# A vision-transformer layer on eight cores: the value projection in three rounded passes, and one product earlier in the router

## The chip, the cores and the metric

The kernel runs on the 8 cores of one Trainium2 chip. Each core handles 4 of the 32 images, runs the same program and exchanges nothing with the others. The metric is the device time of the slowest core in microseconds (us), as a median over several executions.

The names of the engines in the profile are PE (TensorE, matmuls; PEld is its loading of weights), DVE (VectorE), ACT (ScalarE), POOL (GpSimd) and SP (SyncE, which here only issues DMAs).

## The reference, cut to what matters

```
h  = patches(x) @ W_proj + b                     # 64 patches an image, 192 wide
h  = concat([cls, h])                            # 65 tokens an image
a  = layernorm(h)
q, k, v = a @ W_Q + b_Q, a @ W_K + b_K, a @ W_V + b_V     # 12 heads of 64
z  = softmax(mask(q k^T / 8)) v ;  h = h + z @ W_O + b_O
n  = layernorm(h)
router: sigmoid scores of 8 experts, best 2 of 4 groups, best 2 experts, weights cw
h  = h + sum_e cw_e * (silu(n w1_e) * (n w3_e)) w2_e + shared expert
```

All inputs and outputs are float32. The value projection is `a @ W_V`: 192 inputs, 768 outputs.

## The kernel before, in words

A core's 256 patch tokens are two tiles of 128 rows (t = 0, 1). The class token is the same for all images on entry, so it is kept apart as one column. The 192 inputs of a product are cut into 128 (suffix `_a`) and 64 (suffix `_d`). In the `_d` part two products of 64 rows each stand in the upper and lower half of TensorE's rows and run beside each other.

Every engine has its own list of work, written out by hand, and works it off strictly in order; a semaphore wait holds back everything behind it on that engine. No planner is involved.

**DMA.** SP issues all loads of weights, first the pixels, then the query and key weights, `wv` (line 202), `wo`, the FFN weights `wffn` (three groups) and `w2`.

**Attention.** The normalised tokens less the class token are `xs_a` and `xs_d` (DVE, `shifted_tokens`, lines 832 and 835). `values_a(t)` multiplies `xs_a` with `wv` in two float32 matmuls of 384 columns (line 401), `values_d(t)` does the same for the 64-row parts (line 408). A float32 matmul stands in the trace as two passes. Between them lie the scores and the turned probabilities. `attend(t)` makes z, `project(t)` multiplies with `wo` (line 502). DVE makes the softmax (`shift`, `probabilities`; the last step writes `pn`, line 854, from two operands in SBUF).

**The class token's row.** POOL multiplies `wo` with the class values and adds up the result (`osum`, lines 263 to 275). PE spreads it with a matmul (line 509). DVE adds it to the rows (lines 871 and 873), takes mean and variance of the class row (lines 798 to 802), POOL takes the power -0.5 (`inverse_deviation`, line 229), and DVE normalises it into `c_xn2` (lines 807 and 808). Only then does DVE's list come to `keep_h1(0)` (line 879) and, inside it, to its half of `z` for tile 1 (line 861), for which `project(1)` on PE waits.

**Rounded parts.** Units 2 to 7 of the FFN already use three passes in float32r, a rounded format: hi·hi, hi·lo and lo·hi, where hi is the rounded operand and lo the rest. POOL splits the weights of experts 3 to 5 (`w_hi`, `w_lo`, lines 280 to 283: a cast and a subtraction for each of three parts) after `osum` and ahead of the class row's `inverse_deviation` (line 284). ACT and DVE split those of experts 6 to 8.

**Router and FFN.** DVE runs the router in 16 small dependent steps (`route`); the products of FFN units 0 and 1 are put between two of them. `hidden_a(n)` on PE waits for `f_prod` of unit n-3, since it writes the same banks. After the units, PE, DVE and POOL finish together: `down` and `add_down` for the patches; for the class token POOL makes the row sum `ysum`, `class_down` spreads it (line 591) and DVE writes `c_out` (line 999) ahead of its last two additions.

Of the kernel before, what the change touches and what calls it, by code (L numbers as in the profile page):

```python
# [5 lines left out]
F32 = mybir.dt.float32  # L6
F32R = mybir.dt.float32r
BF16 = mybir.dt.bfloat16
ALU = mybir.AluOpType
# [3 lines left out]
P = 128  # L13
# [7 lines left out]
def vit_tower(nc, first, second, rows, rows_b, w_qk0_a, w_qk0_d, w_qk1, w_v, w_o, w_ffn, w_2, out):  # L21
# [7 lines left out]
    DR = D - P  # L29
# [7 lines left out]
    NT = 2  # L37
# [3 lines left out]
    HF = HH * P  # L41
# [5 lines left out]
    with ExitStack() as ctx:  # L47
        def sb(name, shape, dt=F32):
            return ctx.enter_context(nc.sbuf_tensor(name, shape, dt))

        def sem(name):
            return ctx.enter_context(nc.semaphore(name))
# [4 lines left out]
        def bank(n):  # L57
            return pair[n // 2][:, n % 2, :]
# [13 lines left out]
        wv = sb("wv", [P, 3 * HF])  # L72
        wo = sb("wo", [P, HP, D])
        wffn = sb("wffn", [P, NE // EG, 3 * EG * P])
        w2 = sb("w2", [P, NE, D])

        w_hi, w_lo = (sb(n, [P, 2, 3 * EG * P], F32R) for n in ("w_hi", "w_lo"))
        xa_hi, xa_lo, xd_hi, xd_lo = (sb(n, [P, TC + 1], F32R) for n in ("xa_hi", "xa_lo", "xd_hi", "xd_lo"))


# [11 lines left out]
        xs_a, xs_d = (sb(n, [P, NT, P]) for n in ("xs_a", "xs_d"))  # L92
# [42 lines left out]
        d_ffn = [sem(f"d_ffn{n}") for n in range(3)]  # L135
        d_brow, cst_zero, brow_zero, cst_set, cvrow_kept, cv_turned = (sem(n) for n in (
            "d_brow", "cst_zero", "brow_zero", "cst_set", "cvrow_kept", "cv_turned"))
        d_rows, d_v, d_o, d_w2, d_bo, stored = (sem(n) for n in ("d_rows", "d_v", "d_o", "d_w2", "d_bo", "stored"))
# [3 lines left out]
        tok_done, h0_kept, xn1_done, x1_turned, x1_act, x1_dve = (sem(n) for n in (  # L142
            "tok_done", "h0_kept", "xn1_done", "x1_turned", "x1_act", "x1_dve"))
# [6 lines left out]
            "s_done", "s_max", "s_shifted", "s_exp", "s_sum", "p_done", "p_turned", "pt_kept"))  # L150
        z_done, z_act, z_dve, wo_done, xn2_done, x2_turned, x2_act, x2_dve, cxb_done = (sem(n) for n in (
            "z_done", "z_act", "z_dve", "wo_done", "xn2_done", "x2_turned", "x2_act", "x2_dve", "cxb_done"))
        w_split, w_hi_set, x2_hi, x2_lo, x2_pad = (sem(n) for n in ("w_split", "w_hi_set", "x2_hi", "x2_lo", "x2_pad"))
        gate_done, gate_exp, gate_step = (sem(n) for n in ("gate_done", "gate_exp", "gate_step"))
        f_done, f_silu, f_prod, hidc_set, yc_rows, ysum_done, y_done, y_added, yc_done, yc_kept = (sem(n) for n in (
# [11 lines left out]
        W_PARTS = [slice(m * EG * P, (m + 1) * EG * P) for m in range(3)]  # L167
# [51 lines left out]
        def _(pool):  # L219
# [7 lines left out]
            def inverse_deviation(var, done, value):  # L227
                pool.wait_ge(done, value)
                nc.gpsimd.tensor_tensor(var, var, power[0:var.shape[0], :], ALU.pow).then_inc(done, 1)  # L229
# [13 lines left out]
            for h in range(2):  # L243
                m = mask[h * NQ:(h + 1) * NQ, :].rearrange("p (j c) -> p j c", c=NK)[:, :, 0:NQ]
# [11 lines left out]
                                    ).then_inc(consts, 1)  # L256

            pool.wait_ge(cv_kept, 1)  # L260
            pool.wait_ge(d_o, 16)
# [15 lines left out]
            nc.gpsimd.memset(x2_a[:, TC:TC + 1], 0.0)  # L277
            nc.gpsimd.memset(x2_d[:, TC:TC + 1], 0.0).then_inc(x2_pad, 1)
            pool.wait_ge(d_ffn[1], 16)
            for c in W_PARTS:  # L280
                step(nc.gpsimd.tensor_copy(w_hi[:, 0, c], wffn[:, 1, c]))
                ins = nc.gpsimd.tensor_tensor(w_lo[:, 0, c], wffn[:, 1, c], w_hi[:, 0, c].bitcast(F32), ALU.subtract)
            ins.then_inc(w_split, 1)
            inverse_deviation(c_mv[:, 1, 1:2], c_step, 9)
            inverse_deviation(mv2[:, 0, 1:2], ln2[0], 4)
            inverse_deviation(mv2[:, 1, 1:2], ln2[1], 4)
            pool.wait_ge(x2_act, 1)
# [44 lines left out]
        def _(pe):  # L332
# [63 lines left out]
            def values_a(t):  # L396
                b = (4, 6)[t]
                pe.wait_ge(q_kept, t + 3)
                pe.wait_ge(k_kept, t + 3)
                for half in range(2):  # L400
                    pe.matmul(bank(b + half)[:, 0:HF], xs_a[:, t, :], wv[:, half * HF:(half + 1) * HF],  # L401
                              start=True, stop=False, skip_group_check=True)

            def values_d(t):
                b = (4, 6)[t]
                for half in range(2):
                    rows = slice(half * DR, (half + 1) * DR)
                    mm = pe.matmul(bank(b + half)[:, 0:HF], xs_d[rows, t, :], wv[rows, 2 * HF:3 * HF],  # L408
                                   start=False, stop=True, skip_group_check=True)
                mm.then_inc(v_done, 1)  # L410

            def class_values():
# [189 lines left out]
            for part in range(2):  # L602
                mm = pe.transpose(bank(7)[:, part * IMG:(part + 1) * IMG], c_xn1[:, part * P:(part + 1) * P],
                                  ident[0:IMG, 0:IMG])
# [70 lines left out]
        def _(act):  # L675
# [38 lines left out]
            def keep_p(u):  # L714
                act.wait_ge(p_turned, u + 1)
                nc.scalar.copy(pt[:, u].rearrange("p j c -> p (j c)"), bank(u % 2)[:, 0:HF]).then_inc(pt_kept, 1)

            def keep_z(n):
                act.wait_ge(z_done, n + 1)
                t, j, b = Z_PARTS[n]  # L720
                nc.scalar.copy(z[:, j, t, 0:NQ],
                               bank(b)[:, j.start * NQ:j.stop * NQ].rearrange("p (j c) -> p j c", c=NQ)
                               ).then_inc(z_act, 1)
# [39 lines left out]
            keep_v(1, 1)  # L763
            keep_p(2)
            keep_p(3)
            keep_z(1)
            keep_z(2)
            act.wait_ge(d_ffn[2], 16)
            for c in W_PARTS:
                ins = nc.scalar.copy(w_hi[:, 1, c], wffn[:, 2, c])  # L770
# [22 lines left out]
        def _(dve):  # L793
# [94 lines left out]
            def route(between):  # L888
                done = [0]

                def step(ins):
                    ins.then_inc(gate_step, 1)
                    done[0] += 1
                    if done[0] in between:
                        between[done[0]]()
                    dve.wait_ge(gate_step, done[0])

                def ranks(val, n, dst):
                    cmp = g_cmp[:, :, 0:n, 0:n]
                    step(nc.vector.tensor_tensor(cmp, val.unsqueeze(2).to_broadcast([P, NG, n, n]),  # L900
                                                 val.unsqueeze(3).to_broadcast([P, NG, n, n]), ALU.subtract))
                    step(nc.vector.tensor_tensor(
                        cmp, cmp, least[:, 0:n, 0:n].unsqueeze(1).to_broadcast([P, NG, n, n]), ALU.is_ge))
                    step(nc.vector.tensor_reduce(dst, cmp, AX_X, ALU.add))

                pairs = g_s[:].rearrange("p t (a b) -> p t a b", b=2)
                best = g_best[:, :, 0:NR]
                step(nc.vector.tensor_scalar(g_sc[:], g_t[:], 1.0, None, ALU.add))
                step(nc.vector.reciprocal(g_sc[:], g_sc[:]))
                step(nc.vector.tensor_tensor(g_s[:], g_sc[:], gbias.unsqueeze(1).to_broadcast([P, NG, NR]), ALU.add))  # L910
                step(nc.vector.tensor_tensor(g_gs[:], pairs[:, :, :, 0], pairs[:, :, :, 1], ALU.add))
                ranks(g_gs[:], NGRP, g_rank[:, :, 0:NGRP])
                step(nc.vector.tensor_scalar(g_gs[:], g_rank[:, :, 0:NGRP], 1.5, -HUGE, ALU.is_gt, ALU.mult))
                step(nc.vector.tensor_tensor(pairs, pairs, g_gs[:].unsqueeze(3).to_broadcast([P, NG, NGRP, 2]),
                                             ALU.add))
                ranks(g_s[:], NR, g_rank[:])
                step(nc.vector.scalar_tensor_tensor(out=best, in0=g_rank[:], scalar=1.5, in1=g_sc[:],
                                                    op0=ALU.is_lt, op1=ALU.mult))
                step(nc.vector.tensor_reduce(g_sum[:], g_best[:], AX_X, ALU.add))
                step(nc.vector.reciprocal(g_sum[:], g_sum[:]))  # L920
                total = g_sum[:].unsqueeze(2).to_broadcast([P, NG, NR])
                step(nc.vector.tensor_tensor(g_w[:], best, total, ALU.mult))
                assert done[0] == NGS, done[0]

            def product(n):
                c0, count, x0, width, b = FFN[n]
                dve.wait_ge(f_silu, n + 1)
                nc.vector.tensor_tensor(hid[:, c0:c0 + count, x0:x0 + width],  # L928
                                        bank(b + 1)[:, 0:count * width].rearrange("p (e c) -> p e c", c=width),
                                        silu[:, n % 3, 0:count * width].rearrange("p (e c) -> p e c", c=width),  # L930
                                        ALU.mult).then_inc(f_prod, 1)
# [51 lines left out]
            keep_x2_d(0)  # L983
            normalise(1, h1[:, 1, :], xn2, mv2, ln2, 5, xn2_done)
            keep_x2_d(1)
            dve.wait_ge(w_hi_set, 1)
            dve.wait_ge(w_split, 1)
            for c in W_PARTS:
                ins = nc.vector.tensor_tensor(w_lo[:, 1, c], wffn[:, 2, c], w_hi[:, 1, c].bitcast(F32), ALU.subtract)  # L989
            ins.then_inc(w_split, 1)  # L990
            dve.wait_ge(consts, 3)
            dve.wait_ge(gate_exp, 1)
            route({8: lambda: product(0), 15: lambda: product(1)})
            for n in range(2, 8):
                product(n)
            for c in range(NE):
# [86 lines left out]
```

## Time and profile before

| | before |
|---|---|
| median of 3 executions | 63.99 us (63.83 to 64.47) |
| profiled execution, its own time | 64.38 us |
| span of the slowest core in it (core 2) | 62.5 us |
| spans of all cores in it | 61.3 to 62.5 us |
| busy on core 2: PE, DVE, POOL, ACT | 56.4, 37.6, 28.8, 24.8 us |
| granted clock of TensorE | 0.994 to 1.000 |

A span runs from the first to the last instruction of a core; the device time is 1.9 us longer than the longest span in this execution. Busy shares are means over stages with different limits. Times of matmuls overlap, since they are pipelined: what a matmul costs in a row of like ones is the distance between two starts.

### The profile page before, as it was taken

What the parts mean: (1) busy time and instruction counts of PE and PEld (TensorE: products, weight loads), DVE (VectorE), ACT (ScalarE), POOL (GpSimd) and SP (SyncE); (2) the same over time, 40 slices, a digit from 0 to 9 for tenths busy, and PEclk for the clock granted to TensorE, in tenths of its full rate; (3) what the DMA queues carried; (4) which work ended last, traced back from release to release, by engine and by line L of the source; (5) the groups of instructions that cost most, each with busy time, mean ns of one, the idle gap of its engine ahead of it and who ended that gap; (6) DMA issues with size and microseconds to landing.
All of it is one profiled execution on the core that took longest, in us unless ns stands there. A gap on an engine that the chain in (4) does not pass through costs nothing.

```text
span 62.5 us, 1570 instructions; the slowest of 8 cores (61.3 to 62.5 us)
## 1 busy us (share of the span) xinstructions
PE 56.4 (90%) x597; PEld 46.2 (74%) x597; DVE 37.6 (60%) x114; ACT 24.8 (40%) x70; POOL 28.8 (46%) x65
## 2 busy tenths in 40 slices
PE   5999929879999999999999999899999999999920
PEld 1349327768988988756559888789999899999900
DVE  0044104365226856949998574769998902999950
ACT  0700002040959276856658083133935105455000
POOL 5408200324000599989995312248201389838300
PEclk9999999999999999999999999999999999999999
DMA  0599899999999994000000000000000000000003
GB/s 0 131 282 87 210 302 282 282 321 321 321 321 338 311 400 187 33 0 0 0 10 0 0 5 0 0 0 16 0 0 5 0 0 0 0 10 0 0 19 109
DMA packets 2332, 6.73 MB, mean 108 GB/s; under 512 B 266, under 2 KB 916, under 8 KB 2324
## 3 DMA queue, kind: packets, MB, share of 16 engines
q1 hardware_dynamic: 2312, 6.62, 34.8%
q8 instruction: 5, 0.08, 0.6%
q10 hardware_dynamic: 12, 0.00, 0.2%
q14 instruction: 3, 0.02, 0.1%
HBM read 6.42 MB, written 0.20 MB: 106 GB/s over the span
## 4 chain that ended last, share of the span: by engine, by line
PE 49%; DVE 20%; DMA 12%; issue 7%; SPq 4%; ACT 1%; POOL 1%; DVEq 1%
DMA pix<-second 12%; PE pair L502 7%; PE pair L390 5%; PE pair L371 5%; PE pair L401 4%; PE pair L379 4%; PE pair L354 4%; DVE y_out L942 4%; DVE hid L928 4%; SPq L193 4%; DVE w_lo L989 3%; PE pair L485 3%; PE pair L408 3%; PE pair L456 2%; PE pair L341 2%
## 5 line engine op out<-in xcount | busy, mean ns | idle before, releaser
L229 POOL TENSOR_TENSOR mv<-mv,power 128x1 f32<-128x1 f32 x4 | 2.2, 558 | 10.9 <-DVE mv L818 10.9
L585 PE MATMUL pair<-w,hid 128*128 128x192 f32 x36 | 6.3, 329 | 0.0
L341 PE MATMUL pair<-pix 128*128 128x192 f32 x24 | 4.8, 335 | 1.6 <-DMA pix<-first 1.3
L341 PEld LDWEIGHTS pair<-pix 128*128 128x128 f32 x24 | 3.9, 190 | 2.8 <-DMA pix<-first 2.1
L585 PEld LDWEIGHTS pair<-w,hid 128*128 128x128 f32 x36 | 5.8, 190 | 0.1
L335 PE MATMUL pair<-const-bfloat16-1.0 128*128 128x512 bf16 x13 | 4.8, 536 | 0.8 <-PEq L1072 0.8
L942 DVE SCALAR_TENSOR_TENSOR y_out<-pair,g_w,y_out 128x192 f32<-128x192 f32 x16 | 5.4, 405 | 0.0
L694 ACT ACTIVATE q<-pair,wqk 128x128 f32<-128x128 f32 x12 | 3.5, 365 | 4.6 <-PE pair L392 4.6
L307 POOL TENSOR_TENSOR ysum<-ysum 128x192 f32<-128x192 f32 (+1 forms) x7 | 4.6, 654 | 1.4 <-ACT ysum L790 1.0
L730 ACT ACTIVATE silu<-pair 128x258 f32<-128x258 f32 (+2 forms) x8 | 3.1, 410 | 5.3 <-PE pair L563 3.6
L928 DVE TENSOR_TENSOR hid<-pair,silu 128x258 f32<-128x258 f32 (+2 forms) x8 | 3.4, 454 | 2.7 <-ACT silu L730 2.6
L502 PE MATMUL pair<-wo,z 128*128 128x192 f32 x24 | 4.3, 329 | 0.1
L502 PEld LDWEIGHTS pair<-wo,z 128*128 128x128 f32 x24 | 3.8, 190 | 0.2 <-issue 0.2
L371 PE MATMUL pair<-x_a,wqk 128*128 128x128 f32 x24 | 3.6, 286 | 0.3 <-ACT x_a L678 0.3
L542 PE MATMUL pair<-xa_hi,w_hi 128*128 128x258 f32 x12 | 3.7, 308 | 0.1
L841 DVE TENSOR_REDUCE smax<-pair 128x6 f32<-128x390 f32 x4 | 2.2, 560 | 2.5 <-PE pair L456 2.5
L390 PE MATMUL pair<-x_d,wqk 64*128 64x128 f32 x24 | 3.7, 289 | 0.0
L392 PE MATMUL pair<-xs_d,wqk 64*128 64x128 f32 x24 | 3.7, 289 | 0.0
L335 PEld LDWEIGHTS pair<-const-bfloat16-1.0 128*128 128x128 bf16 x13 | 1.5, 125 | 3.0 <-issue 2.7
L371 PEld LDWEIGHTS pair<-x_a,wqk 128*128 128x128 f32 x24 | 3.0, 191 | 0.8 <-issue 0.7
L700 ACT ACTIVATE k<-pair,wqk 128x128 f32<-128x128 f32 x12 | 3.6, 386 | 0.0
L687 ACT COPY h<-pair 128x192 f32<-128x192 f32 x2 | 0.6, 316 | 7.2 <-DVE stats L812 7.2
(158 smaller groups left out, 144.5 us busy)
## 6 DMA issues: line engine op xcount, KB each, us to landing
wffn<-w_ffn SPq DMA_DIRECT2D x3, 576.0 KB, 11.2
pix<-first SPq DMA_DIRECT2D x3, 320.0 KB, 4.1
w<-w SPq DMA_DIRECT2D x1, 864.0 KB, 13.3
wqk<-w_qk SPq DMA_DIRECT2D x1, 588.0 KB, 9.2
wv<-w_v SPq DMA_DIRECT2D x1, 576.0 KB, 7.3
wo<-w_o SPq DMA_DIRECT2D x1, 576.0 KB, 9.3
pix<-second SPq DMA_DIRECT2D x2, 192.0 KB, 7.0
wqk<-w_qk_a SPq DMA_DIRECT2D x1, 384.0 KB, 8.0
```

The costliest lines, as they stand in the source:

```text
L307: return nc.gpsimd.tensor_tensor(ysum[:, to:to + count], ysum[:, to:to + count], ysum[:, c:c + count], ALU.add)
L335: pe.matmul(dst[:, 0:columns], warm, nc.const_aps.tensor(1.0, [P, columns], BF16), start=True, stop=True)
L341: mm = pe.matmul(bank(t)[:, 0:D], x, pix0[:, c, 0:D], start=(t == 0 and c == 0), stop=(c == KC - 1))
L371: pe.matmul(bank(b)[:, j * P:(j + 1) * P], wqk[:, half, j * P:(j + 1) * P], x_a[:, t, :], start=(j == 0), stop=False, skip_group_check=True)
L390: pe.matmul(bank(b)[:, j * P:(j + 1) * P], wqk[0:DR, half, c], x_d[:, t, :], start=False, stop=True, skip_group_check=True)
L392: mm = pe.matmul(bank(b + 1)[:, j * P:(j + 1) * P], wqk[DR:P, half, c], xs_d[DR:P, t, :], start=False, stop=True, skip_group_check=True)
L502: mm = pe.matmul(bank(2 + t)[:, 0:D], z[:, j, t, :], wo[:, j, :], start=(j == 0), stop=(j == HP - 1))
L542: pe.matmul(dst, w_hi[:, g - 1, w], xa_hi[:], start=True, stop=False, skip_group_check=True)
L585: mm = pe.matmul(down_bank(c, t)[:, 0:D], hid[:, c, tile_columns(t)], w2[:, c, :], start=True, stop=True)
L700: ins = nc.scalar.activation(k[:, jj, 2 * t:2 * t + 2, 0:NQ], bank(5 + 2 * (n % 2))[:, j * P:(j + 1) * P].rearrange("p (i c) -> p i c", c=NQ),
L928: nc.vector.tensor_tensor(hid[:, c0:c0 + count, x0:x0 + width], bank(b + 1)[:, 0:count * width].rearrange("p (e c) -> p e c", c=width), si ...
L942: ins = nc.vector.scalar_tensor_tensor(out=y_out[:, t, :], in0=src, scalar=g_w[:, t, c - 1:c], in1=y_out[:, t, :], op0=ALU.mult, op1=ALU.add)
```

## The change

The value projection is computed in three float32r passes instead of one float32 product. POOL splits `wv` (three parts of 384 columns, a cast and a subtraction each) once it has landed, and then `xs_a` and `xs_d` (256 columns each). This work stands in POOL's list ahead of `osum`. Of the split of the experts' weights, POOL keeps two of three parts ahead of the class row's `inverse_deviation`; the third cast goes to ACT (after `keep_p(3)`), the third subtraction stands behind that `inverse_deviation` and ahead of the next. In the router the product of FFN unit 1 is issued after step 13 instead of step 15.

```diff
@@ gpsimd, after the constants
+            pool.wait_ge(d_v, 16)
+            for m in range(3):
+                c = slice(m * HF, (m + 1) * HF)
+                step(nc.gpsimd.tensor_copy(wv_hi[:, c], wv[:, c]))
+                ins = nc.gpsimd.tensor_tensor(wv_lo[:, c], wv[:, c], wv_hi[:, c].bitcast(F32), ALU.subtract)
+            ins.then_inc(wv_split, 1)
+            pool.wait_ge(x1_dve, 4)
+            step(nc.gpsimd.tensor_copy(xsa_hi[:], xs_a[:]))
+            nc.gpsimd.tensor_tensor(xsa_lo[:], xs_a[:], xsa_hi[:].bitcast(F32), ALU.subtract).then_inc(xs_split, 1)
+            step(nc.gpsimd.tensor_copy(xsd_hi[:], xs_d[:]))
+            nc.gpsimd.tensor_tensor(xsd_lo[:], xs_d[:], xsd_hi[:].bitcast(F32), ALU.subtract).then_inc(xs_split, 1)
             pool.wait_ge(cv_kept, 1)
...
             pool.wait_ge(d_ffn[1], 16)
-            for c in W_PARTS:
+            for c in W_PARTS[:2]:
                 step(nc.gpsimd.tensor_copy(w_hi[:, 0, c], wffn[:, 1, c]))
-                ins = nc.gpsimd.tensor_tensor(w_lo[:, 0, c], wffn[:, 1, c], w_hi[:, 0, c].bitcast(F32), ALU.subtract)
-            ins.then_inc(w_split, 1)
+                nc.gpsimd.tensor_tensor(w_lo[:, 0, c], wffn[:, 1, c], w_hi[:, 0, c].bitcast(F32), ALU.subtract)
             inverse_deviation(c_mv[:, 1, 1:2], c_step, 9)
+            pool.wait_ge(w_hi_set, 1)
+            for c in W_PARTS[2:]:
+                nc.gpsimd.tensor_tensor(w_lo[:, 0, c], wffn[:, 1, c], w_hi[:, 0, c].bitcast(F32), ALU.subtract
+                                        ).then_inc(w_split, 1)
@@ tensor
             def values_a(t):
...
+                pe.wait_ge(wv_split, 1)
+                pe.wait_ge(xs_split, 1)
                 for half in range(2):
-                    pe.matmul(bank(b + half)[:, 0:HF], xs_a[:, t, :], wv[:, half * HF:(half + 1) * HF],
-                              start=True, stop=False, skip_group_check=True)
+                    dst, c = bank(b + half)[:, 0:HF], slice(half * HF, (half + 1) * HF)
+                    pe.matmul(dst, xsa_hi[:, t, :], wv_hi[:, c], start=True, stop=False, skip_group_check=True)
+                    pe.matmul(dst, xsa_hi[:, t, :], wv_lo[:, c], start=False, stop=False, skip_group_check=True)
+                    pe.matmul(dst, xsa_lo[:, t, :], wv_hi[:, c], start=False, stop=False, skip_group_check=True)
             def values_d(t):
...
+                pe.wait_ge(xs_split, 2)
+                for xt, wt in ((xsd_hi, wv_hi), (xsd_hi, wv_lo), (xsd_lo, wv_hi)):
+                    for half in range(2):
+                        rows = slice(half * DR, (half + 1) * DR)
+                        mm = pe.matmul(bank(b + half)[:, 0:HF], xt[rows, t, :], wt[rows, 2 * HF:3 * HF],
+                                       start=False, stop=(xt is xsd_lo), skip_group_check=True)
@@ scalar, after keep_p(3)
+            act.wait_ge(d_ffn[1], 16)
+            for c in W_PARTS[2:]:
+                nc.scalar.copy(w_hi[:, 0, c], wffn[:, 1, c]).then_inc(w_hi_set, 1)
@@ vector
-            dve.wait_ge(w_hi_set, 1)
+            dve.wait_ge(w_hi_set, 2)
...
-            route({8: lambda: product(0), 15: lambda: product(1)})
+            route({8: lambda: product(0), 13: lambda: product(1)})
```

## Rows read from the trace of the kernel before

**Rows 1.** Cores: span and mean granted clock of each.
```profile
core 2: 62.5 us, clock 0.998
...
core 5: 62.2 us, clock 0.998
```

**Rows 2.** Chain that ended last, core 2, 35 to 38 us: start, length, what.
```profile
36.74 1.38 PE pair L502 x7
```

**Rows 3.** Timeline, core 2, DVE: start, length, engine, line, operation, [idle before, releaser].
```profile
35.13 0.37 DVE L807 TENSOR_SCALAR c_xn<-c_h,c_mv 4x192 f32<-4x192 f32 x1 [0.65 <-POOL c_mv L229]
...
35.65 0.34 DVE L879 TENSOR_TENSOR h<-pair,h 128x192 f32<-128x192 f32 x1
...
36.30 0.61 DVE L861 COPY z<-pair 128x192 f32<-128x192 f32 x2
```

**Rows 4.** Timeline, core 2, POOL, 20 to 38 us.
```profile
20.91 0.20 POOL L263 TENSOR_TENSOR vcol<-vcol,wqk 128x6 f32<-128x6 f32 x1 [5.93 <-ACT vcol L749]
...
28.45 0.49 POOL L281 CAST w_hi<-wffn 128x384 fp32r<-128x384 f32 x1
29.02 1.00 POOL L282 TENSOR_TENSOR w_lo<-wffn,w_hi 128x384 fp32r<-128x384 f32 x1
29.98 0.82 POOL L281 CAST w_hi<-wffn 128x384 fp32r<-128x384 f32 x1
...
34.56 0.54 POOL L229 TENSOR_TENSOR c_mv<-c_mv,power 4x1 f32<-4x1 f32 x1 [0.81 <-DVE c_mv L802]
```

**Rows 5.** Chain that ended last, core 2, 25 to 29 us: the value matmuls of tile 0.
```profile
25.71 1.49 PE pair L401 x4
...
27.75 0.85 PE pair L408 x4
```

**Rows 6.** Timeline, core 2, PE: float32r passes of 258 columns.
```profile
48.76 0.28 PE L543 MATMUL pair<-xa_lo,w_hi 128*128 128x258 f32 x1
...
48.88 0.28 PE L544 MATMUL pair<-xa_hi,w_lo 128*128 128x258 f32 x1
...
49.23 0.39 PE L542 MATMUL pair<-xa_hi,w_hi 128*128 128x258 f32 x1
```

**Rows 7.** Timeline, POOL, core 2: a subtraction of 258 columns and a copy of 128.
```profile
40.71 0.30 POOL L288 COPY cxb<-x_a 128x128 f32<-128x128 f32 x1
...
42.43 0.73 POOL L292 TENSOR_TENSOR xa_lo<-x_a,xa_hi 128x258 fp32r<-128x258 f32 x1 [1.14 <-ACT xa_hi L778]
```

**Rows 8.** Line 854 on DVE, core 2: shortest, median and longest duration in ns.
```profile
L854 DVE TENSOR_TENSOR pn<-s,rsum x4: 577/758/1128, 21.3 to 31.2; 128x384 f32<-128x384 f32 x4
```

**Rows 9.** Tile `wv`, core 2: its DMA's duration and issue time, and time to landing.
```profile
L202 SPq DMA_DIRECT2D wv<-w_v x1: 328/328/328, 9.0 to 9.0; - x1
...
DMA to landing us min/median/max: 7.3/7.3/7.3
```

**Rows 10.** Tile `wv`, core 5: the same two rows.
```profile
L202 SPq DMA_DIRECT2D wv<-w_v x1: 328/328/328, 8.5 to 8.5; - x1
DMA to landing us min/median/max: 8.4/8.4/8.4
```

**Rows 11.** Timeline, core 5, POOL: the class row's power.
```profile
34.28 0.54 POOL L229 TENSOR_TENSOR c_mv<-c_mv,power 4x1 f32<-4x1 f32 x1 [0.83 <-DVE c_mv L802]
```

**Rows 12.** Timeline, core 2, DVE and POOL: three DVE operations and one of POOL.
```profile
11.78 0.34 DVE L824 TENSOR_SCALAR xn<-h,mv 128x128 f32<-128x128 f32 x1
...
14.62 0.43 DVE L824 TENSOR_SCALAR xn<-h,mv 128x128 f32<-128x128 f32 x1
14.68 0.30 POOL L254 TENSOR_SCALAR_AFFINE_SELECT least<-least 128x64 f32<-128x64 f32 x1
```

**Rows 13.** Timeline, core 2, ACT: the tile-1 half of z.
```profile
36.10 0.67 ACT L721 COPY z<-pair 128x192 f32<-128x192 f32 x2 [1.96 <-PE pair L485]
```

**Rows 14.** Timeline, core 2, around the end: the class token's row sum and its matmul.
```profile
57.81 0.59 POOL L307 TENSOR_TENSOR ysum<-ysum 128x192 f32<-128x192 f32 x1
...
58.45 0.31 PEld L591 LDWEIGHTS pair<-ysum,ones 128*128 128x128 f32 x2
```

More of the change, by code:

```diff
@@ L77, in vit_tower @@
         w_hi, w_lo = (sb(n, [P, 2, 3 * EG * P], F32R) for n in ("w_hi", "w_lo"))
+        wv_hi, wv_lo = (sb(n, [P, 3 * HF], F32R) for n in ("wv_hi", "wv_lo"))
+        xsa_hi, xsa_lo, xsd_hi, xsd_lo = (sb(n, [P, NT, P], F32R) for n in ("xsa_hi", "xsa_lo", "xsd_hi", "xsd_lo"))
         xa_hi, xa_lo, xd_hi, xd_lo = (sb(n, [P, TC + 1], F32R) for n in ("xa_hi", "xa_lo", "xd_hi", "xd_lo"))
@@ L152, in vit_tower @@
             "z_done", "z_act", "z_dve", "wo_done", "xn2_done", "x2_turned", "x2_act", "x2_dve", "cxb_done"))
+        wv_split, xs_split = (sem(n) for n in ("wv_split", "xs_split"))
         w_split, w_hi_set, x2_hi, x2_lo, x2_pad = (sem(n) for n in ("w_split", "w_hi_set", "x2_hi", "x2_lo", "x2_pad"))
@@ L399, in values_a @@
                 pe.wait_ge(k_kept, t + 3)
+                pe.wait_ge(wv_split, 1)
+                pe.wait_ge(xs_split, 1)
                 for half in range(2):
-                    pe.matmul(bank(b + half)[:, 0:HF], xs_a[:, t, :], wv[:, half * HF:(half + 1) * HF],
-                              start=True, stop=False, skip_group_check=True)
+                    dst, c = bank(b + half)[:, 0:HF], slice(half * HF, (half + 1) * HF)
+                    pe.matmul(dst, xsa_hi[:, t, :], wv_hi[:, c], start=True, stop=False, skip_group_check=True)
+                    pe.matmul(dst, xsa_hi[:, t, :], wv_lo[:, c], start=False, stop=False, skip_group_check=True)
+                    pe.matmul(dst, xsa_lo[:, t, :], wv_hi[:, c], start=False, stop=False, skip_group_check=True)
             def values_d(t):
                 b = (4, 6)[t]
[L406 to L409, printed above, removed]
+                pe.wait_ge(xs_split, 2)
[4 more added lines that the diff above has]
+                                       start=False, stop=(xt is xsd_lo), skip_group_check=True)
                 mm.then_inc(v_done, 1)
```

## The prediction

> **What bounds the kernel now.** I read the spans by core first: the slowest, core 2, takes 62.5 us, core 5 follows with 62.2, and the clock is full [rows 1]. The profiled execution took 64.38 us, 1.9 more than that span and 0.39 more than the median of 63.99. Next the chain of waits: PE has the largest share of it, which suggests that shorter matmuls shorten the kernel. The place that decides is where the chain leaves PE for a moment: `project(1)` starts at 36.74 [rows 2]. The timeline of DVE shows why: its half of z for tile 1 starts at 36.30 and takes 0.3 of the 0.61 us given for two, and ahead of it stand h1(0) at 35.65 and the class row's `c_xn2` at 35.13, which waited for POOL's power [rows 3]. POOL's power in turn starts at 34.56, after 0.81 us of idling [rows 4]. So from 34.5 to 36.7 us the path is POOL's power, `c_xn2`, h1(0), z, `project(1)`; PE only comes close to it. POOL was in time there by 0.81 us, and that is its whole reserve.
>
> **The change, part by part.**
>
> *The value matmuls.* Four float32 passes of 384 columns take 1.49 us, the paired 64-row ones 0.85 [rows 5]. A float32r pass of 384 columns is not in the trace. One of 258 takes 0.12 (48.76 to 48.88) [rows 6], so 0.12 is the lower bound and the float32 pass, 1.49 / 4 = 0.37, the upper one. I scale by columns, since it is the nearest row: 0.18. Per tile that is 6 x 0.18 = 1.1 against 1.49, and three pairs, 0.54, against 0.85: 0.7 saved, 1.4 for both tiles (bounds: 2.5 saved, 2.0 lost). PE's new waits, for `wv_split` and `xs_split`, lie behind POOL's work below: it is done by 24.1 us on core 5, and PE wants it from about 25.4 on there (25.71 on core 2 [rows 5], less the 0.28 by which core 5 is ahead [rows 4, 11]). If that cover went, the rest of PE's list would wait with it.
>
> *POOL's list.* Prices first. A cast of 384 columns takes 0.49 and a subtraction 1.00, with 0.08 between them for the semaphore (28.94 to 29.02) and 0.04 of overlap with the next: 1.53 a pair [rows 4]. The second cast took 0.82, 0.33 more: it stood beside a `pn` of DVE. The same happens to DVE: `pn` takes 577 ns alone and up to 1128 beside POOL [rows 8]. I call that a collision, 0.33 us for POOL. For 256 columns a subtraction takes 0.73, and a cast, between a copy of 128 at 0.30 [rows 7] and the 384 at 0.49, 0.39: 1.16 a pair.
>
> POOL's queue from the landing of `wv` to the class row's power is then: 3 x 1.53 = 4.6 for `wv`; 2 x 1.16 = 2.3 for xs; 7.54 for `osum` (20.91 to 28.45, two collisions in it); 2 x 1.53 + 0.33 = 3.4 for two weight parts [rows 4]. Sum 17.8, with three collisions; the new span covers four `pn` and the subtraction of `xs_a`, so I add one more: 18.2 (bounds: no collision, 16.8; five, 18.5). Nothing idles in it: POOL's wait of 5.93 us ahead of `osum` [rows 4] is filled and overfilled.
>
> `wv` lands on core 2 at 9.0 + 7.3 = 16.3 [rows 9], on core 5 at 8.5 + 8.4 = 16.9 [rows 10]. The power can start at 34.5 on core 2, where it started at 34.56: no loss, but also nothing left of PE's gain. On core 5 it starts at 35.1 (33.7 to 35.4) instead of 34.28 [rows 11]: 0.8 later. PE's class matmul waits for `osum` too, but that is inside this queue.
>
> *The third subtraction.* It follows the power without a gap, since ACT's cast is ready: that cast is 0.45 and ACT idles 1.96 us ahead of its half of z [rows 13]; without that cover it would delay z by 0.45. The subtraction is on POOL's port when `c_xn2` becomes ready. Whether such a `c_xn2`, one SBUF input with per-row scalars, is held up, the like operation of line 824 shows: 0.34 alone, 0.43 beside POOL's select, and its end at 15.05 lies 0.07 after the select's at 14.98 [rows 12]. So I take it that it waits for POOL's end. Then `c_xn2` ends at 0.50 + 1.00 + 0.1 = 1.6 us after the power's start instead of 35.13 + 0.37 - 34.56 = 0.94 [rows 3, 4]: 0.66 more (bounds: 0, if DVE comes first, and 1.0, a whole subtraction).
>
> By the Trainium skill ("SBUF — State Buffer", section "Who interferes with whom") POOL and DVE share one port pair, whoever starts first holds it for the whole instruction, and a DVE operation with two SBUF inputs, or a scalar one in a two-port mode, is locked out meanwhile. For the two-input `pn` the trace agrees (577 and 1128 ns). For `c_xn2` the rule gives the same 0.66, and a reading in which only two-input operations are held gives 0.
>
> *The product of unit 1.* `hidden_a(5)` on PE starts at 49.23, while the pass before it ends at 48.88 + 0.12 = 49.00 [rows 6]: at most 0.23 are to be had. DVE's steps only change places, so the router's end stays. But the kernel's end hangs on POOL: the last addition of the class row sum ends at 57.81 + 0.59 = 58.40 and the weight load for its matmul starts at 58.45 [rows 14]. That chain starts from the router's end, so it moves by nothing. I count 0 (bounds: 0.23 saved, 0).
>
> **Sum.** Everything from `project(1)` on keeps its order, so its shift is the end's. Core 5: 62.2 + 0.8 + 0.66 = 63.7. Core 2: 62.5 - 0.06 + 0.66 = 63.1. The slowest is then 1.2 us over 62.5, and the profiled execution would take 65.6. Against the median I take off 0.4, as that execution lay that far above it: **65.2 us**.
>
> **Rivals.**
>
> *DVE is not held up by the third subtraction.* For it: the hold-up rests on one pair of durations that differ by 0.09 [rows 12]. Against it: the later one ends just after POOL's operation. Then only POOL's lateness is left: core 5 at 63.0, 0.5 over; 64.5 at the median.
>
> *PE's gain comes through (faster).* The place is the power's start. If the new POOL work finds its gaps and collides with nothing, the power is free at 33.7 on core 5, and DVE's own chain ahead of it, which comes earlier by about the 0.7 that PE saves before the class matmul, sets it at 33.7 too: 0.6 earlier. With `c_xn2` not held up, and the class row sum early by the same amount, the end comes 0.6 earlier and perhaps 0.2 more from unit 1: 63.3. It decides at POOL's second weight subtraction ending before 34.2 on core 5. Against it: four `pn` that collide today wherever POOL works.
>
> *POOL is later still.* Two more collisions (0.66), or passes that gain nothing: 65.9. If the passes run at the float32 price, the change does not do what it says: PE loses 2.0 instead, and the class matmul, which had some 1 us to wait for POOL, comes 1 us after it: 66.
>
> **Chances.** A measurement of this kernel can tell about 1% from no change, 0.64 us: below 63.35 is faster, above 64.63 slower. My forecast, 0.63: slower 0.59, same 0.04. No hold-up, 0.17: slower 0.04, same 0.12, faster 0.01. PE's gain, 0.08: faster 0.06, same 0.02. Later still, 0.12: slower. Together slower 0.75, same 0.18, faster 0.07. The range reaches down to the no-hold-up case less 0.2, 64.3, and up to 66.0; outside lie the faster case, a little of the case without hold-up and a little of the worst, under 2 in 10.
>
> **What would show it.** Passes 0.18 apart, and 0.7 less per tile, show the matmuls' step right. POOL without an idle gap from the landing of `wv` to the class row's power, which starts near 35.1 on the core where `wv` lands last, shows the queue; an idle gap ahead of the power refutes it. A `c_xn2` (first line) of 0.9 to 1.0 us instead of 0.37, ending with the third subtraction, shows the hold-up; 0.37 refutes it. PE should stand idle ahead of `project(1)` for over 1 us. `hidden_a(5)` should no longer wait, while the class row's matmul still starts right after POOL's last addition. A `wv` that lands much earlier, or a power that starts before DVE's variance is ready, would make the prediction wrong.

## The result, and the profile after

The changed kernel takes 65.75 us at the median of four executions (65.10, 65.46, 66.05, 67.07) against 63.92 for the kernel before, timed beside it. The ratio is 1.023, 95% interval 1.017 to 1.029; the execution of 67.07 is left out of it, as one of its dies ran over 1% longer than the other at a lower clock, and the ratios of the runs below leave out such executions too. So the change makes the kernel slower by about 2%.

The profiled execution took 66.05 us. First the spans and granted clocks of two cores:

```profile
core 1: 63.6 us, clock 1.000
...
core 4: 64.2 us, clock 0.973
```

Core 1 ran at full clock; it is also the core on which the values' weight landed last (16.96 us). Core 4 was slower still, and its clock is not full; that is taken up below. The steps of the prediction are best read on core 1. Its GpSimd, from the landing of `wv` on (start, length, engine, line, operation, [idle before, releaser]):

```profile
17.02 0.50 POOL L266 CAST wv_hi<-wv 128x384 fp32r<-128x384 f32 x1 [2.62 <-DMA wv<-w_v]
...
24.24 0.20 POOL L280 TENSOR_TENSOR vcol<-vcol,wqk 128x6 f32<-128x6 f32 x1
...
35.06 0.54 POOL L233 TENSOR_TENSOR c_mv<-c_mv,power 4x1 f32<-4x1 f32 x1
35.57 0.99 POOL L303 TENSOR_TENSOR w_lo<-wffn,w_hi 128x384 fp32r<-128x384 f32 x1
```

In the kernel before, GpSimd waited 5.93 us ahead of the class row sum and 0.81 us ahead of the power [rows 4]; here no row behind the first of these has idle time before it. VectorE on the same core:

```profile
34.04 0.14 DVE L831 TENSOR_SCALAR c_mv<-c_mv 4x1 f32<-4x1 f32 x1
35.63 1.04 DVE L836 TENSOR_SCALAR c_xn<-c_h,c_mv 4x192 f32<-4x192 f32 x1 [1.45 <-POOL c_mv L233]
36.60 0.30 DVE L837 TENSOR_SCALAR c_xn<-c_h,c_mv 4x64 f32<-4x64 f32 x1
36.83 0.34 DVE L908 TENSOR_TENSOR h<-pair,h 128x192 f32<-128x192 f32 x1
```

The variance is ready at 34.18, and the power starts 0.88 later, because GpSimd is still at its second weight part. Then the first line of the class row's copy takes 1.04 us instead of 0.37 [rows 3] and ends, at 36.67, 0.11 after GpSimd's third subtraction at 36.56. I call this the hold-up. The page is that of the slowest core, core 4. In its chain of waits GpSimd's share is now 28% of the span, where it was 1% on core 2 before:

```profile
PE 38%; POOL 28%; DMA 22%; issue 4%; SPq 1%; DVE 1%; ACT 0%; POOLq 0%
```

The passes themselves, on TensorE of core 1:

```profile
25.53 0.44 PE L424 MATMUL pair<-wv_hi,xsa_hi 128*128 128x384 f32 x1
25.81 0.34 PE L425 MATMUL pair<-wv_lo,xsa_hi 128*128 128x384 f32 x1
25.99 0.34 PE L426 MATMUL pair<-wv_hi,xsa_lo 128*128 128x384 f32 x1
26.16 0.33 PE L424 MATMUL pair<-wv_hi,xsa_hi 128*128 128x384 f32 x1
```

Read the starts, not the lengths, which overlap: 0.28 behind the first of the group, then 0.18 and 0.17.

**One number that orders all runs.** I took for every core the start of the class row's power (the `c_mv` row of GpSimd) and subtracted it from the core's span; what is left I call the tail. In each of these profiled executions the difference is the same on all cores to within 0.1 us, with one exception:

| kernel | start of the power, earliest and latest core | span less that start |
|---|---|---|
| before | 33.35, 34.56 | 27.9 to 28.0 |
| the change | 33.40, 35.06 | 28.5; core 4: 30.0 |
| without hold-up (below) | 32.68, 34.76 | 27.8 to 27.9 |
| float32 values, hold-up kept (below) | 33.17, 34.89 | 28.5 |

So the time is decided by three things: when the power starts on the latest core, a fixed tail of 27.9 us, and 0.6 to 0.7 us of hold-up in it. The hold-up stands ahead of `project(1)`: that starts 37.92 - 35.06 = 2.86 us behind the power on core 1, against 36.74 - 34.56 = 2.18 on core 2 before [rows 2, 4]. What core 4 has on top of that is a fourth.

### The profile page after: what moved, and what is told of

Read it like the earlier page. It is cut to its first block, busy times and chain, and to the rows that moved or that the text cites. A ratio compares the mean times of both kernels' runs of the same rounds, so it can differ in the third digit from the quotient of the medians.

```text
span 64.2 us, 1598 instructions; the slowest of 8 cores (61.9 to 64.2 us)
## 1 busy us (share of the span) xinstructions
PE 58.7 (91%) x605; PEld 50.1 (78%) x605; DVE 38.8 (61%) x114; ACT 25.2 (39%) x71; POOL 34.9 (54%) x74
## 4 chain that ended last, share of the span: by engine, by line
PE 38%; POOL 28%; DMA 22%; issue 4%; SPq 1%; DVE 1%; ACT 0%; POOLq 0%
DMA wv<-w_v 13%; PE pair L611 9%; DMA pix<-first 9%; PE pair L528 6%; POOL osum L282 5%; PE pair L577 5%; POOL wv_lo L267 5%; PE pair L589 4%; POOL w_lo L299 3%; PE pair L568 3%; PE pair L598 3%; POOL osum L287 3%; PE pair L569 2%; PE pair L570 2%; POOL wv_hi L266 2%
## 5 line engine op out<-in xcount | busy, mean ns | idle before, releaser
L528 PE MATMUL pair<-wo,z 128*128 128x192 f32 x24 | 5.8, 409 | 0.6 <-issue 0.6
L528 PEld LDWEIGHTS pair<-wo,z 128*128 128x128 f32 x24 | 5.2, 242 | 0.7 <-issue 0.7
L361 PEld LDWEIGHTS pair<-pix 128*128 128x128 f32 x24 | 4.6, 214 | 0.5 <-issue 0.3
L569 PE MATMUL pair<-xa_lo,w_hi 128*128 128x258 f32 x12 | 3.4, 283 | 0.0
L570 PE MATMUL pair<-xa_hi,w_lo 128*128 128x258 f32 x12 | 3.4, 282 | 0.0
```

What stands on the lines that cost most here:

```text
L361: mm = pe.matmul(bank(t)[:, 0:D], x, pix0[:, c, 0:D], start=(t == 0 and c == 0), stop=(c == KC - 1))
L528: mm = pe.matmul(bank(2 + t)[:, 0:D], z[:, j, t, :], wo[:, j, :], start=(j == 0), stop=(j == HP - 1))
L569: pe.matmul(dst, w_hi[:, g - 1, w], xa_lo[:], start=False, stop=False, skip_group_check=True)
L570: pe.matmul(dst, w_lo[:, g - 1, w], xa_hi[:], start=False, stop=False, skip_group_check=True)
```

## Experiments

The theory at the start: GpSimd's unbroken queue delays the power, the third subtraction holds up VectorE, and TensorE's faster passes reach no end. Each run below takes away one of these or adds to it. The kernel before, run beside them, took 63.74, 63.86 and 63.91 us at the median in the three sets (28, 22 and 17 executions).

**1. The product of unit 1 alone**, on the kernel before:

```diff
-            route({8: lambda: product(0), 15: lambda: product(1)})
+            route({8: lambda: product(0), 13: lambda: product(1)})
```

> The kernel before with the product of unit 1 after router step 13 instead of 15, nothing else. My theory: PE gains 0.2 us at hidden_a(5), but the class row's matmul near the end waits for POOL's row sum, which hangs on the end of the router and not on this product: 63.9 us, no change (within 0.1). Rival: PE and DVE set the end, and 0.2 us come through: 63.7 us.

Measured: 63.68 us, ratio 1.000 (0.996 to 1.004). The gap ahead of `hidden_a(5)` did shrink: it starts 0.23 behind the pass before it, where it was 0.35 (48.88 to 49.23 [rows 6]). Other groups of this line start 0.22 to 0.23 behind as well, so only 0.12 of the prediction's 0.23 were to be had. The end did not move; the class token's matmul near it now waits 0.19 us for GpSimd:

```profile
57.97 0.30 PEld L591 LDWEIGHTS pair<-ysum,ones 128*128 128x128 f32 x2 [0.19 <-POOL ysum L307]
```

**2. The change without the hold-up.** GpSimd waits for the class row's copy before its third subtraction:

```diff
             pool.wait_ge(w_hi_set, 1)
+            pool.wait_ge(c_step, 11)
             for c in W_PARTS[2:]:
```

> The changed kernel, with one wait more on POOL: the third weight subtraction begins only when the class row is normalised (c_step 11). My theory: c_xn2 was held up by that subtraction, so its first line falls from 1.04 to 0.37 us, project(1) starts 0.66 us earlier after the power's start, and the time falls by 0.66: 65.1 us against 65.75. POOL still idles ahead of the next power. Rival: the 1.04 us have another cause; c_xn2 keeps them and the time stays at 65.7 us or rises, as POOL now waits.

Measured: 64.36 us, ratio 1.008 (1.004 to 1.012). Core 1, VectorE and then GpSimd:

```profile
35.33 0.37 DVE L837 TENSOR_SCALAR c_xn<-c_h,c_mv 4x192 f32<-4x192 f32 x1 [1.45 <-POOL c_mv L233]
35.62 0.30 DVE L838 TENSOR_SCALAR c_xn<-c_h,c_mv 4x64 f32<-4x64 f32 x1
...
36.22 0.36 DVE L842 BATCH_NORM_STATS2 stats<-h 128x6 f32<-128x192 f32 x1
36.50 0.60 DVE L891 COPY z<-pair 128x192 f32<-128x192 f32 x2
```

```profile
34.76 0.54 POOL L233 TENSOR_TENSOR c_mv<-c_mv,power 4x1 f32<-4x1 f32 x1
36.06 1.00 POOL L304 TENSOR_TENSOR w_lo<-wffn,w_hi 128x384 fp32r<-128x384 f32 x1 [0.77 <-DVE c_xn L838]
```

The copy is back at 0.37, `project(1)` starts 2.18 us behind the power again (36.94 on core 1), and the tail is 27.8 to 27.9 us: the hold-up is shown, at 0.6 to 0.7 us of tail. The same subtraction now stands beside VectorE's statistics and its copies of z (36.22 to 37.10), and these take their usual time, so not every operation of VectorE is held. What is left, about 0.6 us over the kernel before, is GpSimd's queue. But 65.75 to 64.36 is 1.4 us, more than 0.6: something else had gone with the hold-up.

**3. The change with the values in float32 again**, GpSimd's splits and TensorE's waits for them kept:

```diff
-                    pe.matmul(dst, xsa_hi[:, t, :], wv_hi[:, c], start=True, stop=False, skip_group_check=True)
-                    pe.matmul(dst, xsa_hi[:, t, :], wv_lo[:, c], start=False, stop=False, skip_group_check=True)
-                    pe.matmul(dst, xsa_lo[:, t, :], wv_hi[:, c], start=False, stop=False, skip_group_check=True)
+                    pe.matmul(bank(b + half)[:, 0:HF], xs_a[:, t, :], wv[:, half * HF:(half + 1) * HF],
+                              start=True, stop=False, skip_group_check=True)
...
```

> The changed kernel with the value products again in two float32 matmuls; POOL's whole split stays where it is, its results are not used, and PE still waits for it. My theory: PE's saving of 0.7 us a tile is not on the path, POOL's queue is: the class row's power starts 18.1 to 18.3 us after wv lands, as in the changed kernel, and the time is 65.7 us within 0.3. PE idles less ahead of project(1). Rival: PE's saving is on the path and only hidden by other losses: 1.4 us more, 67.1 us.

Measured: 65.07 us, ratio 1.019 (1.014 to 1.025), so within the interval of the change, though below what I expected. No gain of the passes shows in the time. But the reason was not the one I gave. On core 3, the slowest, the power comes 19.5 us behind the landing of `wv`, and GpSimd waits for VectorE there:

```profile
34.89 0.54 POOL L233 TENSOR_TENSOR c_mv<-c_mv,power 4x1 f32<-4x1 f32 x1 [1.39 <-DVE c_mv L828]
```

It waits so on four of the eight cores, by 0.19 to 1.39 us, and in the change on none. So without the passes the way over TensorE and VectorE bounds some cores, and with them GpSimd's queue bounds all; run 7 shows the same. The spread was wide: two of the six executions, of 66.19 and 66.39 us, had a core at a clock of 0.974, which run 5 takes up.

**4. Tokens split on ScalarE and VectorE**, with run 2's wait:

```diff
-            step(nc.gpsimd.tensor_copy(xsa_hi[:], xs_a[:]))
-            nc.gpsimd.tensor_tensor(xsa_lo[:], xs_a[:], xsa_hi[:].bitcast(F32), ALU.subtract).then_inc(xs_split, 1)
...
+            nc.scalar.copy(xsa_hi[:], xs_a[:]).then_inc(xs_hi, 1)
+            nc.scalar.copy(xsd_hi[:], xs_d[:]).then_inc(xs_hi, 1)
...
+                nc.vector.tensor_tensor(lo[:], x[:], hi[:].bitcast(F32), ALU.subtract).then_inc(xs_split, 1)
```

> The changed kernel with the split of xs taken off POOL (the two casts to ACT after the copy of the class values, the two subtractions to DVE after the probabilities of unit 0), and with the wait of the run without hold-up. POOL's queue is 2.3 us and a collision shorter. My theory: then POOL is in time, the class row's power is set by DVE's variance, which comes about 0.7 us earlier than before through PE's shorter products, and the rest follows: 63.2 us (62.9 to 63.7), faster than before. Rival: DVE and ACT become late by what they took over, or PE waits for the split: 64 us or more.

Measured: 63.56 us, ratio 0.998 (0.994 to 1.001): better than the change, and 0.36 short of what I expected. On core 4, one of the two slowest, GpSimd is no longer late; VectorE is, by 2.40 us:

```profile
33.96 0.54 POOL L233 TENSOR_TENSOR c_mv<-c_mv,power 4x1 f32<-4x1 f32 x1 [2.40 <-DVE c_mv L828]
```

The line of the probabilities' product on VectorE (shortest, median and longest, ns) says why:

```profile
L880 DVE TENSOR_TENSOR pn<-s,rsum x4: 894/974/1136, 20.6 to 30.8; 128x384 f32<-128x384 f32 x4
```

All four collide with GpSimd, where one alone takes 577 [rows 8]. The tokens' two subtractions, which VectorE took over, collide as well and take 0.72 us each. The time moved from one engine's queue to the other's.

**5. The change with TensorE kept busy.** Four products of constants, into a bank that nobody reads, where TensorE waits for the class row:

```diff
             pe.wait_ge(pt_kept, 4)
+            keep_warm(4, bank(0))
             pe.wait_ge(c_step, 11)
```

The reason is a stretch that the prediction had not seen coming. Core 4 of the change by windows (columns: window, length, then busy time and count of PE, PEld, DVE, ACT, POOL, then the granted clock, DMA share and GB/s):

```profile
36.00:37.00 1.00, 0.25 (x2) 0.22 (x3) 0.97 (x4) 0.73 (x2) 0.00 (x0) 1.00 0.00 0
37.00:37.50 0.50, 0.50 (x3) 0.50 (x4) 0.41 (x3) 0.00 (x0) 0.00 (x0) 0.99 0.00 0
37.50:38.50 1.00, 1.00 (x5) 1.00 (x4) 0.39 (x2) 0.00 (x0) 0.55 (x1) 0.50 0.00 0
...
39.50:40.80 1.30, 1.30 (x6) 1.15 (x5) 0.04 (x1) 0.00 (x0) 0.00 (x0) 0.50 0.00 0
40.80:42.00 1.20, 1.00 (x8) 0.71 (x7) 1.09 (x5) 0.27 (x1) 0.01 (x1) 0.96 0.00 0
```

TensorE stood idle for 1.01 and 0.62 us, started `project(1)` at 37.00, and from about 37.5 to 40.8 the granted clock is 0.50, the 1.2 GHz level. The twelve matmuls of `project(1)` take 3.72 us there in the chain of waits, 2.20 on core 1. That is core 4's tail of 30.0 instead of 28.5.

> The changed kernel with four more keep-warm products on TensorE between the fourth turned probability tile and its wait for the class row's normalised copy, where it stood idle for 1.01 us on core 4; nothing else differs. Theory: that idle time, together with the 0.62 us that follow, is what let the granted clock fall to the 1.2 GHz level in project(1) on single cores (mean clock 0.973 to 0.974 in 2 of 4 executions of the changed kernel and 2 of 6 of its form with full-precision values, in none of the 63 executions of the kernels whose class row is not held up). Then no core has a mean clock under 0.98 in any execution, and the median is about 65.3 us (65.0 to 65.5), that is without the executions of 66 us and over. Rival 1: the falls have another cause and some executions still show a core at 0.974 and a time over 66 us; median 65.4 to 65.8. Rival 2: the additional products run into the class row's transposition and cost more than they save: above 65.7.

Measured: 64.90 us (64.68 to 64.98), ratio 1.016 (1.013 to 1.019). In six executions no core is below 0.993. On core 5, the slowest, the additional products (the view begins with the second of the four) fill the first gap, and the clock stays:

```profile
35.67 0.82 PE L355 MATMUL pair<-const-bfloat16-1.0 128*128 128x512 bf16 x3
36.44 0.28 PE L670 MATMUL pair<-ident,c_xn 4*128 4x4 f32 x2
37.40 1.05 PE L528 MATMUL pair<-wo,z 128*128 128x192 f32 x5 [0.68 <-issue]
```

```profile
37.50:38.50 1.00, 1.00 (x7) 1.00 (x8) 0.30 (x3) 0.00 (x0) 0.55 (x1) 1.00 0.00 0
```

The time fell below what I expected, and the spread is gone. In the change the two executions with a fall of the clock took 66.05 and 67.07 us, the two without 65.10 and 65.46, so the falls are most of the rest of its loss. That the products prevent them is likely and not certain: if 4 of 10 executions fall, as in the change and run 3, six without a fall come by chance about once in twenty times (0.6 to the sixth power). The copy still takes 1.04 us here, so this run also separates the terms: 64.90 - 64.36 = 0.54 us is the hold-up alone.

**6. GpSimd's queue one subtraction longer**, on run 2's kernel:

```diff
             ins.then_inc(wv_split, 1)
+            nc.gpsimd.tensor_tensor(pool_extra[:], wv[:, c], wv_hi[:, c].bitcast(F32), ALU.subtract)
```

> The version without the hold-up (64.36 us) with one more subtraction of 128x384 (1.00 us alone) on GpSimd right behind the split of the values' weight, written to a tile that nobody reads. Theory: GpSimd's queue from the landing of the values' weight to the class row's power works without a break and sets the end one to one; the power comes 19.0 us behind the landing (18.0 without the addition), and the time grows by 0.9 to 1.0 to 65.3 us (65.1 to 65.6). Rival: the queue has slack on the slowest core or another engine bounds it there as well (VectorE's probabilities, which end at a like time): growth of 0.5 us or less, under 64.9 us.

Measured: 65.25 us, ratio 1.023 (1.018 to 1.027), 0.89 over run 2. Core 3, the slowest, where the weight landed at 16.5:

```profile
34.55 0.99 POOL L301 TENSOR_TENSOR w_lo<-wffn,w_hi 128x384 fp32r<-128x384 f32 x1
35.50 0.54 POOL L234 TENSOR_TENSOR c_mv<-c_mv,power 4x1 f32<-4x1 f32 x1
```

The power comes 19.0 us behind the landing, as expected, 18.9 to 19.1 on all eight cores, where run 2 has 18.0 to 18.1; the tail stays at 27.8 to 27.9. So in the trace GpSimd's queue sets the end one to one. In two of the six executions, of 65.63 and 65.71 us, a core showed a clock of 0.967 and 0.969, although the class row is not held up here; no trace shows where. Without these two the median is 65.1, 0.7 over run 2.

**7. Run 2's kernel with the values in float32** (the edit of run 3):

> The version without the hold-up (64.36 us) with the values' products done as before in one float32 product each; GpSimd still splits weight and tokens, and TensorE still waits for the split. Theory: TensorE's 0.7 us a tile are no part of the way to the end, since the next thing on it waits for VectorE and GpSimd: 64.4 us (64.2 to 64.6). Rival: the three passes do save time at the end, and without them it is 0.4 to 1.4 us longer: 64.8 us or more.

Measured: 64.28 us (63.84 to 65.22), ratio 1.005 (1.002 to 1.008), as run 2. But the trace does not bear out my reason for it. On core 6, the slowest, GpSimd waits:

```profile
34.48 0.54 POOL L233 TENSOR_TENSOR c_mv<-c_mv,power 4x1 f32<-4x1 f32 x1 [0.85 <-DVE c_mv L829]
```

while on core 5 it does not (34.14, no idle time before). So two limits stand at nearly the same height: GpSimd's queue where the weight lands late, and the way over TensorE and VectorE to the variance elsewhere. Lowering one alone cannot show. That made me try to lower both.

**8. Run 4's kernel, GpSimd kept off the probabilities' products.** Class row sum behind the first product, its additions behind the second, weight parts cast by ScalarE and subtracted late:

```diff
+            pool.wait_ge(p_done, 1)
             pool.wait_ge(cv_kept, 1)
...
+            pool.wait_ge(p_done, 2)
             for j in range(3):
                 nc.gpsimd.tensor_tensor(osum[:, j], osum[:, j], osum[:, 3 + j], ALU.add).then_inc(pool_step, 1)
...
```

> The version that splits the tokens on ScalarE and VectorE (63.56 us) with GpSimd's two-input operations kept away from VectorE's products of the probabilities: class row sum behind the first of them, its additions behind the second; the cast of the FFN weight's parts goes to ScalarE and their subtractions stand behind the class row's normalised copy, behind that of token tile 1 and behind the class columns. Theory: in the version before it these products took 0.89, 1.01, 0.94 and 1.14 us on the slowest core instead of 0.57, some 1.7 us on VectorE, which sets the class row's variance there; about half of it reaches the end: 62.8 us (62.5 to 63.3), faster than the kernel before the change by over 1%. Rival: GpSimd's moved work meets other VectorE work (normalisation of the tokens, the FFN weight's second split) or comes too late for FFN unit 2: 63.5 us or more.

Measured: 63.47 us, ratio 0.995 (0.992 to 0.998). The products took 557 to 816 ns on core 7, but the rival came true as well: the tail is 28.2 to 28.3 on all cores. VectorE's own weight split waited for GpSimd's last part, and the router began behind it, 44.24 - 33.90 = 10.34 us after the power (core 7):

```profile
41.70 2.62 DVE L1021 TENSOR_TENSOR w_lo<-wffn,w_hi 128x384 fp32r<-128x384 f32 x3 [0.24 <-POOL w_lo L306]
44.24 0.17 DVE L936 TENSOR_SCALAR g_sc<-g_t 128x24 f32<-128x24 f32 x1
```

**9. The same with one part early**, between the last product and the power, and the last part ahead of VectorE's split:

```diff
+            pool.wait_ge(p_done, 4)
+            pool.wait_ge(d_ffn[1], 16)
+            c = W_PARTS[0]
+            step(nc.gpsimd.tensor_copy(w_hi[:, 0, c], wffn[:, 1, c]))
+            nc.gpsimd.tensor_tensor(w_lo[:, 0, c], wffn[:, 1, c], w_hi[:, 0, c].bitcast(F32), ALU.subtract)
             inverse_deviation(c_mv[:, 1, 1:2], c_step, 9)
...
```

> The version kept free of collisions (63.47 us) with the first part of FFN unit weight 1 cast and subtracted by GpSimd between VectorE's last product of the probabilities and the class row's power, and the other two parts' subtractions behind the class row's copy and behind that of token tile 1, so that none stands beside VectorE's own weight split. Theory: in that version the time from the class row's power to the end of a core is 28.2 to 28.3 us on all cores against 27.8 to 27.9 in the versions without hold-up, because its last subtraction (40.61 on core 7) lengthened VectorE's split and put the router 0.33 us later; with it moved the stretch is 27.9 again and the power comes as before, so 63.1 us (62.8 to 63.4). Rival: the early part makes the power late (GpSimd works 1.5 us from the last product on, and the variance is there 2.4 us behind it, so little room) or meets VectorE's additions in front of it: 63.5 us or more.

Measured: **63.11 us** (62.80 to 63.39), ratio 0.987 (0.983 to 0.991): faster than both kernels. The tail is 27.8 to 27.9 again, the router begins 9.95 us after the power (43.42 - 33.47), and three of the four products are free (both on core 7):

```profile
L886 DVE TENSOR_TENSOR pn<-s,rsum x4: 558/558/697, 20.8 to 30.5; 128x384 f32<-128x384 f32 x4
```

**10. Run 9's order without any split of the values**, float32 products as before the change: the lines that split weight and tokens on GpSimd, ScalarE and VectorE are left out.

> The same order of GpSimd's and ScalarE's work as the version with the early part, but values' products in one float32 product each, as before the change, and neither the values' weight nor the tokens split by any engine. Theory: the three passes give nothing to the end in this order either, and the split costs VectorE 0.8 us for its two subtractions and a longer first product; the time is 62.7 us (62.3 to 63.1) or at any rate below that of the version with the split. Rival: with GpSimd out of the way TensorE's products do set the pace, 0.7 us a tile: 63.4 us or more, above the version with the split.

Measured: 63.67 us, ratio 0.997 (0.994 to 1.000), and 0.56 slower than run 9. Here I was wrong and the rival right. On all eight cores GpSimd idles about 1.35 us ahead of the power, in run 9 0.7 to 0.9. The chain of core 1, the slowest, stays on TensorE from 25.0 to 33.8 us; its value products and, below them, those of run 9 (chain of core 7):

```profile
25.97 1.49 PE pair L414 x4
...
28.02 0.84 PE pair L421 x4
...
29.67 1.29 PE pair L414 x4
...
31.82 0.85 PE pair L421 x4
```

```profile
27.08 0.73 PE pair L434 x6
...
30.58 0.72 PE pair L434 x6
```

In run 9 the six full-height passes of tile 0 take 25.21 to 26.48 and those of tile 1 28.62 to 29.66 in the same chain. The sums are 4.47 and 1.27 + 0.73 + 1.04 + 0.72 = 3.76: the passes save 0.71 us on TensorE. The 0.56 us are what is left of that at the end, since run 10 also leaves out what the split costs GpSimd, ScalarE and VectorE. The order alone is worth little: the interval of run 10 reaches 1.000.

## Why the prediction was right, and where it was off

The prediction said 65.2 us, slower, with a range of 64.3 to 66.0; the median is 65.75. Its main mechanism, GpSimd's queue and the hold-up, is what the runs show, but two of the four executions (66.05 and 67.07) lie above the range for a reason that is not in it. Its steps:

- **GpSimd's queue: right.** Predicted 18.2 us from the landing of `wv` to the power, without an idle gap; measured 17.9 to 18.1 on all eight cores. By parts on core 1: 4.6 for the weight (4.6 predicted), 2.6 for the tokens (2.3), 7.8 for the class row sum (7.5), 3.1 for two parts of the FFN weight (3.4). The latest power was predicted at 35.1 and came at 35.06. Run 6 shows that the queue counts one to one in the trace.
- **The hold-up: right.** 0.66 predicted for the class row's copy, 1.04 - 0.37 = 0.67 measured; 0.6 to 0.7 us in the tail and 0.54 us in the time (runs 2 and 5). By the Trainium skill ("SBUF — State Buffer", section "Who interferes with whom") the port pair that GpSimd and VectorE share belongs to whichever starts first for its whole instruction. The traces agree: the scalar operation on the class row ended 0.11 after GpSimd's subtraction. The reading that only two-input operations are held has fallen.
- **ScalarE's cast and the product of unit 1 at nothing: right.** With the cast and without the hold-up, in run 2, `project(1)` starts as far behind the power as before (2.18 us). Run 1 moved nothing. On core 1 after, the class token's weight load again waits for GpSimd's last addition, by 0.18 us.
- **The passes: mis-sized.** Predicted 0.18 apart and 0.7 saved per tile. They are 0.17 to 0.18 apart, but a group that stands behind other work pays about 0.2 to begin, in float32 as in passes (the 1.49 of tile 0 against 1.29 for tile 1 in run 10; 1.27 against 1.04 in run 9). That was inside the 1.49 and 0.85 which I set the passes against, and not in the price of the passes. So 0.71 is saved in both tiles together, half of the 1.4. It did not matter to the change's time, as GpSimd came last on all eight cores.
- **The idle time ahead of `project(1)`: seen, its price missed.** TensorE did stand idle there for over 1 us, as the prediction said. That the granted clock might fall behind it was in no term of the sum. Of the kernels with the hold-up and without the additional products, 4 of 10 executions had one core at 0.973 or 0.974, the profiled one and that of 67.07 among them. This cost core 4 a further 1.5 us.
- **From the profiled execution to the median: the size was off.** I took 0.4 off, as if the change would scatter like the kernel before. With the clock's falls, two of four executions lay at or above 66, and the median came out 0.55 above the forecast. In run 5, without falls, it is 64.90, 0.3 below it. The two deviations partly cancel, so that the median stayed inside the range is partly luck.

So the loss is made up, from 63.8 before, of about 0.55 for GpSimd's queue (run 2), 0.54 for the hold-up (run 5 against run 2) and 0.85 for falls of the clock (the change against run 5). This last rests on four executions; the two of them without a fall are 0.2 and 0.56 above run 5. The terms are taken across sets in which the kernel before itself differs by up to 0.18 us.

The rival in which TensorE's gain comes through put the point of decision at GpSimd's second weight subtraction being done before the power is wanted. Runs 9 and 10 bear it out: with that met, and most collisions gone, the passes with their split are worth 0.56 us. The prediction's remark that TensorE only comes close to the path holds behind the power. Ahead of the power TensorE was on the path in the kernel before, by a small margin; VectorE's way to the variance began with a wait for the class token's matmul, of 0.19 to 0.23 us on all eight cores (core 2):

```profile
32.96 0.35 DVE L871 TENSOR_TENSOR c_h<-pair,c_row 4x192 f32<-4x192 f32 x1 [0.20 <-PE pair L509]
```

In run 7 the way over TensorE bounds the slowest core.

What stays open is what makes the clock fall. In the same execution core 1, with gaps of 0.96 and 0.62 us at the same place, kept its full clock, and so did core 5 with 1.13 and 0.62, while core 4, with 1.01 and 0.62, lost it. In run 6's profiled execution TensorE on core 3 stood idle for 1.72 us ahead of the class token's matmul and kept its clock too. So the length of a gap alone does not decide it. Where the clock fell in two other executions of run 6 no trace shows. In 64 executions of the kernels of runs 1, 2, 4, 7, 8 and 9 no core was below 0.99.

## What to carry to other kernels

Before work is given to an engine that looks half idle, add up its queue from the last input that it waits for to the next result that others need from it: here 5.9 us of idle time were on paper free, yet the queue behind them had 0.81 us to spare. Place each large two-input operation of GpSimd by what VectorE does at that moment; the same work in another order and with some of it shared out made the difference between 65.75 and 63.11 us. And when a change saves time on one engine with no effect, test it again after the limit beside it is lowered, before it is thrown out.

## What the runs showed of the hardware that I had not expected

- TensorE's granted clock fell to the 1.2 GHz level for about 3.3 us on one core, after two gaps of 1.01 and 0.62 us with 0.25 us of work between them, and not on core 5 of the same execution with gaps of 1.13 and 0.62. With products of constants in the first gap it fell in none of six executions.
- A float32r pass of 384 columns costs about 0.175 us in a group. What a group costs to begin depends on what stands before it: the same four float32 passes took 1.49 us behind the scores and 1.29 behind the transposition of the probabilities (run 10).
- A VectorE subtraction of two SBUF inputs, 128x256 into float32r, took 0.41 us where it began 0.15 ahead of GpSimd's next product (run 8, core 7) and 0.72 where GpSimd's products were already under way (run 4); GpSimd's own subtraction of 128x384, 1.00 alone, took 1.31 in run 6, where it began while a product of VectorE was under way (20.28 to 21.60 on core 3).
